# Depool ahead of most projected blocks of x, and gathers, projections and router blocks in one loop

**Profiler page.** One profiled execution on the slowest core, in us unless ns is written; L12 is line 12 of the kernel. 1 busy time (PEld: TensorE's weight loads), 2 busy tenths in 40 slices (PEclk: granted clock), 3 DMA queues, 4 the chain that ended last, 5 costly groups with the idle time before them and its releaser, 6 DMA issues.

```text
span 1301.0 us, 19231 instructions
## 1 busy us (share of the span) xinstructions
PE 1165.7 (90%) x7062; PEld 854.6 (66%) x7062; DVE 527.4 (41%) x1281; ACT 463.5 (36%) x1067; POOL 481.1 (37%) x498
## 2 busy tenths in 40 slices
PE   4965999999977899999999999999948999999995
PEld 3755999999964444545545554434427988898885
DVE  5665222211117886766768667521061010001110
ACT  4111222221100355556655565663312333333331
POOL 1151111111103276855757576670002333333331
PEclk9855999999996799999999999999967999999998
DMA  6154778788841000000000000013006999999994
GB/s 212 65 166 168 296 290 296 282 301 316 311 160 48 1 1 1 1 17 1 1 2 17 1 1 17 10 40 134 1 1 214 308 314 293 324 312 311 286 298 121
DMA packets 48505, 193.10 MB, mean 148 GB/s; under 512 B 7931, under 2 KB 28797, under 8 KB 32413
## 3 DMA queue, kind: packets, MB, share of 16 engines
q1 hardware_dynamic: 35886, 170.93, 36.7%
q0 software_dynamic: 10464, 18.36, 6.0%
q10 hardware_dynamic: 2062, 2.60, 0.6%
HBM read 175.48 MB, written 16.38 MB: 147 GB/s over the span
## 4 chain that ended last, share of the span: by engine, by line
PE 65%; DMA 16%; DVE 9%; issue 5%; ACT 3%; POOL 1%; SPq 1%; POOLq 0%; ACTq 0%; DVEq 0%
PE PQ L413 17%; DMA out<-Z,SI 13%; PE PB L429 9%; PE PB L520 7%; PE PQ L505 7%; PE PB L489 5%; PE PQ L559 4%; PE PB L510 4%; PE PB L291 4%; DVE Z L924 3%; PE PQ L489 3%; DMA V<-in_ctx 1%; DMA Z<-xn,SI 1%; PE PQ L291 1%; DVE SM L606 1%
## 5 line engine op out<-in xcount | busy, mean ns | idle before, releaser
L413 PEld LDWEIGHTS PQ<-Z,WS 128*128 128x128 f32 x2720 | 325.1, 194 | 20.3 <-issue 14.2
L413 PE MATMUL PQ<-Z,WS 128*128 128x128 f32 x2720 | 330.7, 278 | 7.4 <-issue 6.2
L429 PE MATMUL PB<-WS,Z 128*128 128x256 f32 x992 | 234.3, 379 | 0.0
L924 DVE TENSOR_REDUCE Z<-PB 128x1 f32<-128x402 f32 x340 | 183.4, 568 | 79.3 <-PE PB L489 78.1
L429 PEld LDWEIGHTS PB<-WS,Z 128*128 128x128 f32 x992 | 179.1, 190 | 19.3
L505 PE MATMUL PQ<-QS,KS 128*128 128x512 f32 x416 | 173.5, 432 | 3.3 <-ACT Z L1136 2.0
L1074 ACT ACTIVATE Z<-PQ,WS 128x128 f32<-128x128 f32 x312 | 88.9, 368 | 198.3 <-PE PQ L413 182.8
L505 PEld LDWEIGHTS PQ<-QS,KS 128*128 128x128 f32 x416 | 77.0, 189 | 103.2 <-issue 67.6
L489 PE MATMUL PB<-KS,QS 128*128 128x402 f32 x340 | 132.2, 398 | 13.3 <-DVE Z L950 4.8
L1136 ACT ACTIVATE WS<-PQ 128x512 f32<-128x512 f32 x208 | 109.6, 604 | 83.7 <-PE PQ L505 83.7
L1136 ACT ACTIVATE Z<-PQ 128x512 f32<-128x512 f32 x208 | 109.8, 603 | 78.9 <-PE PQ L505 78.8
(11 more groups left out here) (240 smaller groups left out, 1205.0 us busy)
## 6 DMA issues: line engine op xcount, KB each, us to landing
WS<-in_w SPq DMA_DIRECT2D x62, 1024.0 KB, 5.1
WS<-in_w SPq DMA_DIRECT2D x23, 2048.0 KB, 8.1
WS<-in_w SPq DMA_DIRECT2D x39, 1028.0 KB
xn<-WS SPq DMA_DIRECT2D x32, 128.0 KB, 1.7
X<-in_x SPq DMA_DIRECT2D x4, 512.0 KB, 12.1
WS<-yd SPq DMA_DIRECT2D x4, 512.0 KB, 5.4
out<-X SPq DMA_DIRECT2D x4, 512.0 KB, 2.9
dep_d<-Z SPq DMA_DIRECT2D x13, 128.0 KB, 1.7
```

The source lines that it names most:

```text
L413: t = e.matmul(bank[:, j * P:j * P + P], w[:, k, o:o + P], FXT[i % 2][:, k * P:k * P + P], start=k == 0, stop=k == 1)
L429: t = e.matmul(y, FS[c % 4][:, j * P:j * P + P], w[:, 4 * n + j, :], start=n == 0 and j == 0, stop=n == 1 and j == 3)
L924: e.tensor_reduce(MP[j % 2][:, i:i + 1], PB[bank_of["pc", r]][:, 0:PIECE], AX.X, ALU.max).then_inc(v_pc, 1)
```

**Starting point.**

- median of 3 runs: 1296.11 us (1296.09 to 1307.48)
- the profiled execution: 1302.82 us, span 1301.0 us
- mean granted TensorE clock: 0.94
- TensorE busy: 1165.7 us (90%)
- VectorE busy: 527.4 us (41%)
- ScalarE busy: 463.5 us (36%)
- GpSimd busy: 481.1 us (37%)

**Task.**

```python
# first cross attention
h = rmsnorm(layernorm(x), g_res)
h = einsum('bld,ed->ble', h, W_in) + b_in
h_patch = rmsnorm(ctx, g_init)
# depool: scan over the patches, s[t] = a * s[t-1] + u[t]
_, s = associative_scan(comb, (a_b, u), axis=1)
plug = clip(cumsum(boundary_mask) - 1, 0, plen - 1)
x = x + tanh(g_xattn[0]) * (depool[plug] + h)
# first feed-forward
logits = layernorm(x) @ router_w + router_b
# softmax, argmax, expert of each token, scaled by its probability ...
# then a second attention and a second feed-forward (top 2 of 8)
```

**Patch.**

- `mixed` holds two blocks of x, then the thirteen of the depool with one of x behind every fourth (five in all, numbers 0 to 4).
- The other eleven blocks of x go through a loop that also holds the router's blocks. TensorE: turn and project block c of x, then turn the normed rows of block c-7 and multiply those of block c-8. VectorE: add the projection of block b, then the gathered rows, statistics, and the norm of block b-5. ScalarE: both copies out of PSUM, and the rows that `scaled` norms.
- `scaled` moves from VectorE (subtract, multiply) to ScalarE (`Identity` with scale and bias); VectorE prepares the bias `shift` = -mean * rst2.
- The power for the depool (`rs`) is asked for ahead of the first depool block, with no block of x in front of it on VectorE.
- `XN` and `XT` lie in `WS[0]` instead of `WS[1]`, so that the load of the first expert's weights into `WS[0]` waits for the logits and the stores of `XN`.
- The turns of `XN` use PSUM banks 0 and 1, the logits bank 2.

```diff
-        XN, XT = HIN, HT
+        XN = [WS[0][:, 1024 + 256 * i:1280 + 256 * i] for i in range(4)]
+        XT = [WS[0][:, 2048 + 256 * i:2304 + 256 * i] for i in range(4)]
...
-        mixed = [("x", c) for c in range(4)]
+        EARLY = 5
+        mixed = [("x", 0), ("x", 1)]
         for c in range(NK):
-            mixed += [("dep", c)] + ([("x", 4 + c // 2)] if c % 2 else [])
-        mixed += [("x", c) for c in range(10, NC)]
+            mixed += [("dep", c)] + ([("x", 2 + c // 4)] if c % 4 == 3 else [])
...
@@ TensorE
-                    if c == NC - 1:
-                        project(c)
-            for c in range(NC + 1):
+            def turn_xn(c):
+                e.wait_ge(v_xn, c + 1)
+                if c >= 2:
+                    e.wait_ge(a_xt, c - 1)
+                e.transpose(PB[c % 2][:, 0:P], XN[c % 4][:, 0:P], ident)
+                e.transpose(PB[c % 2][:, P:2 * P], XN[c % 4][:, P:2 * P], ident).then_inc(t_xn, 1)
+
+            def logits_of_block(b):
+                e.wait_ge(a_xt, b + 1)
+                if b == 0:
+                    e.wait_ge(v_dep, NK)
+                    e.wait_ge(d_small, 96)
+                e.matmul(PB[2][:, b * E:b * E + E], XT[b % 4][:, 0:P], rw0s[:, 0:E], start=True, stop=False)
+                e.matmul(PB[2][:, b * E:b * E + E], XT[b % 4][:, P:2 * P], rw0s[:, E:2 * E], start=False,
+                         stop=True).then_inc(t_lg, 1)
+
+            for c in range(EARLY, NC + 8):
                 if c < NC:
-                    e.wait_ge(v_xn, c + 1)
...
+                    turn_h(c)
+                if c <= NC:
+                    project(c - 1)
+                if 0 <= c - 7 < NC:
+                    turn_xn(c - 7)
+                if 0 <= c - 8:
+                    logits_of_block(c - 8)
+            e.wait_ge(v_h0, NC)
...
@@ VectorE
-            def scaled(c):
-                if c >= 4:
-                    e.wait_ge(t_hin, c - 3)
-                e.tensor_scalar(HIN[c % 4], X[:, c, :], mean[:, c:c + 1], rst2[:, c:c + 1], ALU.subtract,
-                                ALU.mult).then_inc(v_hin, 1)
+            e.scalar_tensor_tensor(shift, mean, -1.0, rst2, ALU.mult, ALU.mult).then_inc(v_shift, 1)
...
             for kind, c in mixed:
                 if kind == "x":
-                    scaled(c)
-                    if c == 2:
-                        e.wait_ge(a_tg, 1)
-                        for row_of in (gIB, bIB):
-                            vc.step(e, e.tensor_scalar(row_of, row_of, tg[:, 0:1], None, ALU.mult))
                     if c >= 2:
                         projected(c - 2)
                 else:
...
                         e.tensor_scalar(rs, rs, 1.0 / (2 * D), EPS, ALU.mult, ALU.add).then_inc(v_pw, 1)
+                        e.wait_ge(a_tg, 1)
+                        for row_of in (gIB, bIB):
+                            vc.step(e, e.tensor_scalar(row_of, row_of, tg[:, 0:1], None, ALU.mult))
                         e.wait_ge(p_pw, 2)
...
-            e.wait_ge(v_h0, NC)
             for b in range(NC + 5):
                 if b < NC:
+                    if b >= EARLY - 2:
+                        projected(b)
+                    e.wait_ge(v_h0, b + 1)
                     e.wait_ge(d_dg[b % 4], landed(b, 4))
...
@@ ScalarE
-            for c in range(NC):
-                e.wait_ge(t_hin, c + 1)
+            def scaled(c):
+                if c == 0:
+                    e.wait_ge(v_shift, 1)
                 if c >= 4:
-                    e.wait_ge(t_h, c - 3)
-                e.activation(HT[c % 4], PB[4 + c % 2][:, 0:D], ACT.Copy).then_inc(a_ht, 1)
...
+                    e.wait_ge(t_hin, c - 3)
+                e.activation(HIN[c % 4], X[:, c, :], ACT.Identity, bias=shift[:, c:c + 1],
+                             scale=rst2[:, c:c + 1]).then_inc(a_hin, 1)
+
+            scaled(0)
+            scaled(1)
+            for c in range(NC + 7):
+                if c < NC:
+                    e.wait_ge(t_hin, c + 1)
+                    if c >= 4:
+                        e.wait_ge(t_h, c - 3)
+                    e.activation(HT[c % 4], PB[4 + c % 2][:, 0:D], ACT.Copy).then_inc(a_ht, 1)
+                if c + 2 < NC:
+                    scaled(c + 2)
+                r = c - 7
+                if r >= 0:
+                    e.wait_ge(t_xn, r + 1)
+                    if r >= 4:
+                        e.wait_ge(t_lg, r - 3)
+                    e.activation(XT[r % 4], PB[r % 2][:, 0:D], ACT.Copy).then_inc(a_xt, 1)
...
@@ SyncE
             def free0(i):
-                if i == 1:
+                if i == 0:
+                    e.wait_ge(t_lg, NC)
+                    for k in range(4):
+                        e.wait_ge(d_xn[0][k], landed(NC - 1, 4))
+                else:
                     e.wait_ge(t_tab[0], 1)
                     e.wait_ge(d_xl[0][0], 16)
-                    for k in range(4):
-                        e.wait_ge(d_xn[0][k], landed(NC - 1, 4))
```

More of the change, by code:

```diff
@@ L35 @@
 C_N = 1354
-SMN = 3080
+SMN = 3096
 def constants():
@@ L138, in build @@
         hst, cn, wrp = sm(NC), sm(NC), sm(4)
+        shift = sm(NC)
         hoh = sm(NK * NC).rearrange("p (j c) -> p j c", c=NC)
@@ L194, in build @@
         v_u, t_dep, v_dep, v_win = sem("v_u"), sem("t_dep"), sem("v_dep"), sem("v_win")
-        v_hin, t_hin, a_ht, t_h, v_h0, v_x1 = (sem(n) for n in ("v_hin", "t_hin", "a_ht", "t_h", "v_h0", "v_x1"))
+        v_shift, a_hin, t_hin, a_ht, t_h, v_h0, v_x1 = (sem(n) for n in ("v_shift", "a_hin", "t_hin", "a_ht", "t_h", "v_h0", "v_x1"))
         v_xn, t_xn, a_xt, t_lg = sem("v_xn"), sem("t_xn"), sem("a_xt"), sem("t_lg")
@@ L309, in turn_h @@
             def turn_h(c):
-                e.wait_ge(v_hin, c + 1)
+                e.wait_ge(a_hin, c + 1)
                 if c >= 2:
@@ L344, in _ @@
                         project(c - 1)
-                    if c == NC - 1:
-                        project(c)
-            for c in range(NC + 1):
-                if c < NC:
-                    e.wait_ge(v_xn, c + 1)
[L352 to L359, removed]
-                        e.wait_ge(v_h0, NC)
[L361 to L364, removed]
+            def turn_xn(c):
[13 more added lines that the diff above has]
+            for c in range(EARLY, NC + 8):
+                if c < NC:
+                    turn_h(c)
[6 more added lines that the diff above has]
+            e.wait_ge(v_h0, NC)
             def ranks(l):
@@ L706, in _ @@
                         evac_dep(c - 1)
[L707 to L710, removed]
+            evac_dep(NK - 1)
             def route(l, rb, nt, logits):
@@ L823, in _ @@
             e.wait_ge(d_small, 96)
-            route(0, rb0s, NT0, PB[6][:, 0:NC * E].rearrange("p (c e) -> p c e", e=E))
+            route(0, rb0s, NT0, PB[2][:, 0:NC * E].rearrange("p (c e) -> p c e", e=E))
             vc.step(e, e.tensor_scalar(mb[:, 0:NK], mski, -MASKED, MASKED, ALU.mult, ALU.add))
```

**Forecast.** Up to 117 us one chain to the router was taken as the bound, with the experts unchanged behind it. Earlier gathers, less the joint loop's cost, plus a faster tail gain 7 us: 1296.1 less 7 is 1289 us, range 1283 to 1299.

**After the run.** Change in run time: -0.4%.

The kernel after the change took 1294.47 us (median of 10 runs, 1286.46 to 1297.3), the kernel before 1298.16 us (10 runs, 1294.64 to 1307.48): a ratio of 0.996, 95% interval 0.9941 to 0.998, that is 5.2 us less by the ratio (2.6 to 7.7); the two medians lie 3.7 us apart. The profiled executions span 1294.6 and 1301.0 us.

What follows compares the result with a forecast made beforehand.

Steps and rivals of the forecast that it cites:

- The power asked for early: Start of the depool: with no block of x in front, VectorE's power comes near 27.5 us; depool starts about 4 us earlier.
- First gather near 53 us: End of the depool: its stores land earlier, so the gathers start near 53 us instead of 60.28.
- the 3 us for three blocks of x fewer between the depool's thirteen: Within the depool: three blocks of x instead of six, so its last store lands about 3 us earlier still.
- 1.7 us a block in the joint loop: Joint loop: each block takes 1.7 us on VectorE and also on TensorE, putting the last add near 82 us against 87.3.
- VectorE's 1.7: VectorE in the joint loop: 1.28 us from add to add, plus about 0.4 for the projection.
- TensorE's 1.7: TensorE in the joint loop, at full clock: about 1.1 us for turn and projection, 0.6 for the router.
- Restart at half clock: TensorE, idle until the third gather has landed, restarts at half clock and rises within some 6 us.
- 0.6 us a block in the tail, at full clock: Router's tail on TensorE: about 0.6 us a block instead of 1.17 at half clock, worth 2 to 3 us.
- The joint loop as a cost: Joint loop: costs some of the about 7 us that gathers alone would gain, at 1.7 us a block against 1.28.
- The weights of the first expert: Start of the experts: the later weight load, waiting for the logits, is hidden by the 20 us of routing.
- the 89.5 forecast: End of the router: logits end near 89.5 us instead of 97, 7 us gained.
- The strongest way to the other side: Joint loop: TensorE stays at half clock, about 3.2 us a block for ten blocks; logits end near 102, kernel 1301 us.

**Why the prediction held in its sum, and where its steps missed.**

The kernel became 5.2 us faster by the ratio (0.996, 0.9941 to 0.998; medians 1298.16 and 1294.47 us). The forecast was 7 us less, 1289 us, with a range of 1283 to 1299. The main cause: the route to the experts starts 7.93 us earlier, at 89.16 us instead of 97.09, because the depool is written and its gathers start 10.6 us earlier, and because the adds of gathered rows no longer stand behind the last projection. No part does it alone. With the new order alone the route started at 93.25 us and the time did not move measurably (0.9993). With the order and the joint loop but the norm still on VectorE it started at 93.3 us, no earlier than with the order alone. With the joint loop and the norm on ScalarE but the old order it started at 101.19 us, and the kernel was slower (1.0039).

Point by point:

- **The power asked for early.** The prediction said that the depool would start about 4 us earlier, as VectorE no longer has four blocks of x in front of the power. Held, with a little more: the power runs at 27.61 us instead of 32.53, and the first depool product at 30.91 instead of 35.74.
- **First gather near 53 us.** It came at 49.69. The term that missed is the 3 us for three blocks of x fewer between the depool's thirteen: from the first depool product to the first gather 5.8 us went (24.5 before, 18.8 after). Three blocks at 1.08 us each, as TensorE took them at full clock in the kernel before, explain 3.2. The rest fits the clock, which the term left out: before, TensorE idled 3.02 us ahead of the depool and was back at 2.4 GHz only 6.3 us into it (42.03); now it comes without a pause and is there after 1.1 us (32.00).
- **1.7 us a block in the joint loop.** It took 2.01. Both engines were sized too small. VectorE's 1.7 was 0.4 for the projection on top of 1.28. But the add waits for the projection in front of it and starts 0.52 us behind it, where an operation that need not wait starts 0.40 us behind. TensorE's 1.7 was 1.89 where it waited for nothing. And neither runs ahead of the other: in seven of the last eight passes VectorE adds a projection within 0.07 us of the end of its product, and TensorE turns normed rows within 0.06 us of the end of their norm. With the norm of x put back into VectorE's loop, 0.4 us of work a block, six blocks took 13.0 us from add to add instead of 12.2, only 0.14 more each, so VectorE's own work does not make up all of the 2.01.
- **Restart at half clock.** Held: 1.19 us for a product pair at 56.83 us, 0.60 at 62.15.
- **0.6 us a block in the tail, at full clock.** Wrong: 1.17, as before. The tail was to give 2 to 3 us; from the last add to the route it was 9.24 us against 9.81. TensorE idles 1.36 us at the end of the loop's projections, and the clock falls to 1.2 GHz 0.8 us behind the pause. With the pause filled by three products that nobody reads, the tail ran at 0.68 us a block and the route started 2.2 us earlier, at 86.9. The Trainium skill says on the page "TensorE: Matmul & The Clock Gate", Part 1, that the throttled state is the default and activity releases it; the trace agrees behind the long pause, with 1.19 us a pair behind 9.24 us of idling, and behind the short one a turn soon takes 0.42 to 0.45 us.
- **The joint loop as a cost.** The prediction counted it as what takes something back. Against separate loops it is a gain of 2.74 us: with order and norm but all projections ahead of the adds the route started at 91.90 us. The path that the prediction did not see runs through GpSimd, whose program holds the power of the first four blocks behind the seventh gather. With separate loops VectorE's statistics came late, GpSimd stood 5.43 us in front of that power, with nine gathers behind it, and VectorE later waited 2.45 us for gathered rows. In the joint loop the first add is at 52.63 us and that first power does not wait. No run moved the power by itself, so this share is read from the rows and not shown by a change. The Trainium skill says on the page "TensorE: Matmul & The Clock Gate", Part 2 ("What happens when you issue a matmul"), that TensorE is the only engine that reorders; the trace agrees for GpSimd, where gathers whose rows had long been written stayed behind the power.
- **The norm on ScalarE.** The prediction gave it no term of its own. With the norm back on VectorE the route starts 4.1 us later (93.3) and the gain is gone (0.9999). The first gather is then 2.6 us later and the loop 1.9 longer. Of the 2.6, 1.9 are there by the fourth depool block: TensorE idled 1.32 us ahead of the depool and ran at 1.2 GHz until about 36 us. Without the joint loop the same move is worth 1.35 us.
- **The weights of the first expert.** The prediction said that their later load is hidden. Held: the first product comes 21.13 us behind the start of the route, before 21.14.

That 89.16 us stands beside the 89.5 forecast is luck. The gathers came 3.3 us sooner than forecast, the way from the first gather to the last add took 30.2 us instead of 29, and the tail to the route 9.2 instead of 7.5: three misses that cancel. The strongest way to the other side, TensorE at half clock through the whole joint loop, did not come about with the new order (granted clock 1.00 from 65 to 82 us); with the old order and the joint loop two projections did meet a slow TensorE, and that kernel lost.

What stays open: whether the whole 7.93 us reaches the end. The time shows 2.6 to 7.7 us. From the start of the route to the end the profiled executions took 1203.9 us before, 1205.4 after, and 1199.7 to 1203.5 in the five other kernels tried, with nothing changed there. That spread of 5.7 us is as large as the effect. One part of it is the last layer's experts, where the scatters wait for each other: from the first one to the end 302.7 us before, 305.6 after, 300.2 to 302.9 in the others. What sets it was not tried. The last 0.7 of the 2.6 us by which the norm on VectorE delays the first gather were not traced to a wait either.

**What to carry to other kernels.**

Before an early producer is counted as a gain, follow the engine that consumes it through its own program: a small operation between two transfers (here a power between gathers) ties the later ones to an engine that seemed to be only downstream. Size a new step in a loop from rows that wait for each other, not from overlapped ones, and look at both engines when they hand blocks to and fro. And look for the last pause of TensorE ahead of a run of small products: where the clock falls there, three idle products can be cheaper than the fall.

**What the runs showed of the hardware.**

A pause of 1.36 us behind a stretch at 2.4 GHz was followed by 1.2 GHz 0.8 us after work resumed, when only turns of 128 columns and products of 8 followed. With the pause filled the same small work kept 2.4 GHz for about 4 us (81.65 to 85.9) and fell to 1.2 for the last block's products alone.

On VectorE an add that waits for the semaphore of the operation in front of it starts 0.52 us after it, where an operation that does not wait starts 0.40 us after the same kind of projection. The rows do not have to be the same: in the kernel before, the first add takes block 0 and stands behind the projection of block 15, timeline of the kernel before:

```profile
61.64 0.48 DVE L676 SCALAR_TENSOR_TENSOR X<-PB,SM,X 128x256 f32<-128x256 f32 x1
62.04 0.41 DVE L671 TENSOR_SCALAR WS<-X,SM 128x256 f32<-128x256 f32 x1
...
64.90 0.48 DVE L676 SCALAR_TENSOR_TENSOR X<-PB,SM,X 128x256 f32<-128x256 f32 x1 [0.38 <-PE PB L323]
65.42 0.42 DVE L809 TENSOR_TENSOR X<-WS,X 128x256 f32<-128x256 f32 x1
```
